# Decoder attention: four banks for score tiles, value turn in halves, float32r masks, first layer norm with z by ScalarE

**Profiler page.** One profiled execution on the slowest core, in us unless ns is written; L12 is line 12 of the kernel. 1 busy time (PEld: TensorE's weight loads), 2 busy tenths in 40 slices (PEclk: granted clock), 3 DMA queues, 4 the chain that ended last, 5 costly groups with the idle time before them and its releaser, 6 DMA issues. The chain is left out here.

```text
span 1749.8 us, 20683 instructions
## 1 busy us (share of the span) xinstructions
PE 1570.9 (90%) x6848; PEld 1048.5 (60%) x6848; DVE 1316.8 (75%) x1911; ACT 949.2 (54%) x1719; POOL 646.8 (37%) x494
## 2 busy tenths in 40 slices
PE   4899999999999999999999998577899777888999
PEld 3566776676776666666666665464555455445444
DVE  7878878788788788788788775784677588678881
ACT  3455555555555655655655554344468776667630
POOL 1346466556556565565565645302110100000000
PEclk9999999999999999999999999788879656998999
DMA  4101111111111111110100100414352200010120
GB/s 180 32 25 49 37 48 37 37 49 37 38 47 37 49 38 35 49 49 25 56 30 25 49 13 25 165 60 89 88 72 44 93 1 1 0 37 13 38 83 36
DMA packets 30816, 83.66 MB, mean 48 GB/s; under 512 B 5990, under 2 KB 7288, under 8 KB 30456
## 3 DMA queue, kind: packets, MB, share of 16 engines
q1 hardware_dynamic: 30712, 82.35, 16.4%
HBM read 69.75 MB, written 12.58 MB: 47 GB/s over the span
## 5 line engine op out<-in xcount | busy, mean ns | idle before, releaser
L578 DVE SCALAR_TENSOR_TENSOR acc<-pj,sc_o,acc 128x1024 f32<-128x1024 f32 x222 | 281.6, 1280 | 92.2 <-PE pj L716 90.3
L684 POOL TENSOR_TENSOR prob<-prob,inv_total 128x512 f32<-128x512 f32 (+3 forms) x256 | 179.3, 722 | 337.2 <-DVE inv_total L623 337.2
L578 DVE SCALAR_TENSOR_TENSOR q_acc<-pj,sc_q,q_acc 128x1024 f32<-128x1024 f32 x194 | 249.1, 1284 | 49.0 <-PE pj L716 46.3
L716 PE MATMUL pj<-ctx_hi,w_o 128*128 128x512 f32 x512 | 228.9, 447 | 2.4 <-ACT w_o L454 1.1
L716 PE MATMUL pj<-zT_hi,w_q 128*128 128x512 f32 x512 | 224.6, 439 | 3.9 <-PEq L147 3.1
L716 PE MATMUL pj<-zT_lo,w_q 128*128 128x512 f32 x512 | 203.1, 397 | 0.0
L716 PE MATMUL pj<-ctx_lo,w_o 128*128 128x512 f32 x512 | 201.7, 394 | 0.0
L761 PE MATMUL ps<-kT,qT 128*128 128x512 f32 (+3 forms) x512 | 184.5, 442 | 14.0 <-ACT prob L513 12.0
L513 ACT ACTIVATE prob<-ps,low_max 128x512 f32<-128x512 f32 (+3 forms) x256 | 134.3, 527 | 95.5 <-DVE low_max L616 92.1
L787 PE MATMUL pv<-probT,v 128*128 128x512 f32 (+3 forms) x512 | 179.0, 433 | 0.6 <-DVE ctx_lo L627 0.6
L503 ACT ACTIVATE probT<-pt 128x512 f32<-128x512 f32 (+3 forms) x256 | 111.6, 436 | 78.8 <-PE pt L775 73.6
(11 more groups left out here) (345 smaller groups left out, 3180.6 us busy)
## 6 DMA issues: line engine op xcount, KB each, us to landing
raw_q<-in_w_q SPq DMA_DIRECT2D x32, 512.0 KB, 3.5
raw_o<-in_w_o SPq DMA_DIRECT2D x32, 512.0 KB, 3.6
x_ring<-qk_kept SPq DMA_DIRECT2D x64, 128.0 KB, 5.1
ln_x<-in_x SPq DMA_DIRECT2D x8, 512.0 KB, 6.5
raw_kv<-in_w_k SPq DMA_DIRECT2D x8, 512.0 KB, 3.6
raw_kv<-in_w_v SPq DMA_DIRECT2D x8, 512.0 KB, 3.6
x<-in_x SPq DMA_DIRECT2D x8, 512.0 KB, 7.1
x_kept<-x SPq DMA_DIRECT2D x8, 512.0 KB, 3.5
```

The source lines that it names most:

```text
L578: dve.scalar_tensor_tensor(out=to, in0=pj[U.slot(h, kind, n)][:], scalar=col(kind, h, n), in1=to, op0=ALU.mult, op1=ALU.add).then_inc(evac ...
L684: pool.tensor_tensor(prob[:, k % PROBS, 0:w], prob[:, k % PROBS, 0:w], inv_total[:, n:n + 1].to_broadcast([P, w]), ALU.mult).then_inc(norm ...
L716: ins = pe.matmul(pj[U.slot(h, kind, n)][:, b * S:(b + 1) * S], lhs[:, n * P:(n + 1) * P], part[:, b * S:(b + 1) * S], start=m == 0, stop= ...
```

**Timings so far.**

| | before |
|---|---|
| median of three runs | 1755.88 us |
| the profiled execution's own time | 1751.88 us |
| its span, first to last instruction | 1749.8 us |
| mean granted clock of TensorE | 0.941 of full |
| busy: TensorE / VectorE / ScalarE / GpSimd | 1570.9 / 1316.8 / 949.2 / 646.8 us |
| attention loop, first score of head 0 to first score of head 31 | 71.7 to 1068.8 us |

**Computes.**

```python
q = _dequant_matmul(hidden_states, qw_q, scales_q)   # 32 heads of 128
k = _dequant_matmul(hidden_states, qw_k, scales_k)   # 8 heads of 128, each for 4 query heads
v = _dequant_matmul(hidden_states, qw_v, scales_v)
q = _apply_rope(q, cos, sin); k = _apply_rope(k, cos, sin)
scores = jnp.einsum('bhqd,bhkd->bhqk', q, k) / math.sqrt(HD)
scores = jnp.where(causal[None, None], scores, jnp.finfo(scores.dtype).min)
attn = jax.nn.softmax(scores.astype(jnp.float32), axis=-1)
ctx = jnp.einsum('bhqk,bhkd->bhqd', attn, v)
return _dequant_matmul(ctx, qw_o, scales_o)
```

**Patch.** Score tile n goes to the bank named by `SCORE_IN[n]`: `ps0, ps1, pt, ps0, ps1, ps0, pv, ps1`, and waits for the exponential of the last tile in the same `ps` bank (`score_before`), or, in `pt` and `pv`, for the end of the head before. The first transposes into `pt` and the first value product into `pv` wait for the exponential of the tile that lay there. The value turn runs its batches at places 14 and 16, their copies at 15 and 17. Mask and identity of the mask product are float32r. In the layer norm z is ScalarE's (Identity with scale and shift), the roots are taken for two tiles at a time, and the Newton step for two tiles, with one operation more for the shift. In head 0 a K unit moves from place 8 to 3 and F units from 3 to 6 and from 6 to 8; its value products, swap and conversion are shifted by a place or so. `C_V0` is 9, as `C_KV0` is, so that line changes nothing.

```diff
@@ -46,24 +46,28 @@
 C_WKV = 19
-T_V = 17
-C_V = 18
+T_V = 14
+C_V = 15
 F_K = 8
...
-FIRST = ('Q', 'Q', 'Q', 'F', 'Q', 'Q', 'F', 'Q', 'K', 'Q', 'Q', 'F', 'F', 'K', 'K', '', '', 'K', '', '')
+FIRST = ('Q', 'Q', 'Q', 'K', 'Q', 'Q', 'F', 'Q', 'F', 'Q', 'Q', 'F', 'F', 'K', 'K', '', '', 'K', '', '')
+SCORE_IN = ('ps0', 'ps1', 'pt', 'ps0', 'ps1', 'ps0', 'pv', 'ps1')
+T_V2 = 16
+C_V2 = 17
 R_AT = 1
+C_V0 = 9
 R_FROM = 1
...
 P_Q = 6
-PV_FIRST = {15: (0, (0, 1)), 16: (0, (2,)), 17: (0, (3,)), 18: (1, (0, 1, 2, 3))}
+PV_FIRST = {15: (0, (0,)), 16: (0, (1, 2)), 17: (0, (3,)), 18: (1, (0, 1, 2, 3))}
 HI_FIRST = {17: 0, 18: 1}
...
 FV_T = 13
-FV_C = 14
-C_SWQ_FIRST = 14
-C_WQ_FIRST = 17
+FV_C = 15
+C_SWQ_FIRST = 13
+C_WQ_FIRST = 16
 FK_PRO = 19
@@ -174,10 +178,11 @@
         mask = sb("mask", [P, P], BF16, att)
+        mask_r, ident_r = sb("mask_r", [P, P], F32R, att), sb("ident_ra", [P, P], F32R, att)
         eps = sb("eps", [P, 1], F32, att)
         early = Early(nc, att)
-        layernorm_in(nc, a, acc, zT_hi, zT_lo, ident, ident_bf, mask, eps, early)
-        attention_loop(nc, a, acc, zT_hi, zT_lo, ident, ident_bf, mask, early)
+        layernorm_in(nc, a, acc, zT_hi, zT_lo, ident, ident_bf, mask, mask_r, ident_r, eps, early)
+        attention_loop(nc, a, acc, zT_hi, zT_lo, ident, ident_r, mask_r, early)
     return acc, ident, ident_bf
@@ -228,7 +233,7 @@
-def layernorm_in(nc, a, acc, zT_hi, zT_lo, ident, ident_bf, mask, eps, early):
+def layernorm_in(nc, a, acc, zT_hi, zT_lo, ident, ident_bf, mask, mask_r, ident_r, eps, early):
@@ -247,12 +252,12 @@
         r = sb("ln_r", [P, NT])
-        t = sb("ln_t", [P, NT])
+        t, shift = sb("ln_t", [P, NT]), sb("ln_shift", [P, NT])
         pt = ctx.enter_context(nc.psum_tensor("ln_pt", [P, 4, 512], F32))
...
         made, var_ready, sd_ready = sem("ln_made"), sem("ln_var"), sem("ln_sd_ready")
-        chain, z_ready, turned, hi_done, lo_done = (sem(f"ln_{n}") for n in
-                                                    ("chain", "z_ready", "turned", "hi", "lo"))
+        chain, r_ready, z_ready, turned, hi_done, lo_done = (sem(f"ln_{n}") for n in
+                                                             ("chain", "r_ready", "z_ready", "turned", "hi", "lo"))
         ctx.callback(lambda: retire(nc, used))
@@ -275,6 +280,8 @@
             pool.tensor_copy(ident_bf[:], ident[:]).then_inc(made, 1)
+            pool.tensor_copy(ident_r[:], ident[:]).then_inc(made, 1)
+            pool.tensor_copy(mask_r[:], mask[:]).then_inc(made, 1)
             pool.memset(acc[:], 0.0).then_inc(made, 1)
@@ -294,19 +301,12 @@
-            def normalise(i):
-                c = slice(i, i + 1)
-                var = mv[:, i, 1:2]
-                dve.wait_ge(sd_ready, i + 1)
-                link(dve.reciprocal(r[:, c], sd[:, c]))
-
-                link(dve.tensor_scalar(t[:, c], var, LN_EPS, r[:, c], ALU.add, ALU.mult))
-                link(dve.tensor_scalar(t[:, c], t[:, c], r[:, c], -0.5, ALU.mult, ALU.mult))
-                link(dve.tensor_scalar(t[:, c], t[:, c], 1.5, r[:, c], ALU.add, ALU.mult))
-                if i >= 2:
-                    dve.wait_ge(turned, 2 * (i - 1))
-                dve.tensor_scalar(z[:, i % 2, :], x[:, i, :], mv[:, i, 0:1], t[:, c],
-                                  ALU.subtract, ALU.mult).then_inc(z_ready, 1)
+            def finish(i):
+                c = slice(i, i + 2)
+                dve.wait_ge(sd_ready, i // 2 + 1)
+                rsqrt_newton(dve, link, r[:, c], sd[:, c], mv[:, c, 1], t[:, c], LN_EPS)
+                dve.scalar_tensor_tensor(out=shift[:, c], in0=mv[:, c, 0], scalar=-1.0, in1=t[:, c],
+                                         op0=ALU.mult, op1=ALU.mult).then_inc(r_ready, 1)
@@ -317,29 +317,51 @@
             stats(0)
-            for i in range(NT):
-                if i + 1 < NT:
-                    stats(i + 1)
-                normalise(i)
-                if i:
-                    low(i - 1)
+            stats(1)
+            stats(2)
+            finish(0)
+            stats(3)
+            for i in range(2, NT, 2):
+                if i + 2 < NT:
+                    stats(i + 2)
+                finish(i)
+                low(i - 2)
+                if i + 3 < NT:
+                    stats(i + 3)
+                low(i - 1)
+            low(NT - 2)
             low(NT - 1)
...
         def _(act):
+            def root(i):
+                act.wait_ge(var_ready, i + 2)
+                act.activation(sd[:, i:i + 2], mv[:, i:i + 2, 1], ACT.Sqrt, bias=eps[:]).then_inc(sd_ready, 1)
+
+            def high(i):
+                for h in range(2):
+                    u = 2 * i + h
+                    act.wait_ge(turned, u + 1)
+                    act.activation(zT_hi[:, 4 * h:4 * h + 4, i * P:(i + 1) * P],
+                                   pt[:, u % 4, :].rearrange("p (k c) -> p k c", c=P),
+                                   ACT.Copy).then_inc(hi_done, 1)
+
             act.wait_ge(made, 3)
-            for i in range(NT + 1):
-                if i < NT:
-                    act.wait_ge(var_ready, i + 1)
-                    act.activation(sd[:, i:i + 1], mv[:, i, 1:2], ACT.Sqrt, bias=eps[:]).then_inc(sd_ready, 1)
+            root(0)
+            for i in range(NT):
+                if i % 2 == 0:
+                    act.wait_ge(r_ready, i // 2 + 1)
+                if i >= 2:
+                    act.wait_ge(turned, 2 * (i - 1))
+                act.activation(z[:, i % 2, :], x[:, i, :], ACT.Identity, bias=shift[:, i:i + 1],
+                               scale=t[:, i:i + 1]).then_inc(z_ready, 1)
+                if i % 2 == 0 and i + 2 < NT:
+                    root(i + 2)
+                if i:
+                    high(i - 1)
                 early.convert_first(act, i)
-                if i:
-                    for h in range(2):
-                        u = 2 * (i - 1) + h
-                        act.wait_ge(turned, u + 1)
-                        act.activation(zT_hi[:, 4 * h:4 * h + 4, (i - 1) * P:i * P],
-                                       pt[:, u % 4, :].rearrange("p (k c) -> p k c", c=P),
-                                       ACT.Copy).then_inc(hi_done, 1)
+            high(NT - 1)
+            early.convert_first(act, NT)
@@ -356,7 +378,7 @@
-def attention_loop(nc, a, acc, zT_hi, zT_lo, ident, ident_bf, mask, early):
+def attention_loop(nc, a, acc, zT_hi, zT_lo, ident, ident_r, mask_r, early):
     with ExitStack() as ctx:
@@ -400,6 +422,18 @@
         spare_added, q_whole = sem("spare_added"), sem("q_whole")
+
+        score = [{"ps0": ps[0], "ps1": ps[1], "pt": pt, "pv": pv}[name] for name in SCORE_IN]
+
+        def score_before(k):
+
+            h, n = divmod(k, len(TILES))
+            if SCORE_IN[n] in ("pt", "pv"):
+                return 0
+            for m in range(k - 1, -1, -1):
+                if SCORE_IN[m % len(TILES)] == SCORE_IN[n]:
+                    return m + 1
+            return 0
@@ -463,8 +497,8 @@
-            def copy_v(to, count):
-                for b in range(B):
+            def copy_v(to, count, batches=range(B)):
+                for b in batches:
                     due(act, vt_done, count + b)
@@ -510,14 +544,14 @@
                         due(act, t_done, k - PROBS + 1)
-                        act.activation(prob[:, k % PROBS, 0:w], ps[n % 2][:, 0:w], ACT.Exp,
+                        act.activation(prob[:, k % PROBS, 0:w], score[n][:, 0:w], ACT.Exp,
                                        bias=low_max[:, n:n + 1], scale=-1.0,
...
                         convert(w_o, raw_o, ld_o, h * 16, w_o_ready)
-                    if h > 0 and i == C_KV0 and has_kv(h) and j % 2 == 0:
+                    if h > 0 and i == (C_V0 if j else C_KV0) and has_kv(h) and j % 2 == 0:
@@ -542,8 +576,8 @@
                         copy_v(v[:, 0, :], 1)
-                    if i == C_V and j == REP - 1 and has_kv(h):
-                        copy_v(v[:, (g + 1) % 2, :], g * 2 + 3)
+                    if i in (C_V, C_V2) and j == REP - 1 and has_kv(h):
+                        copy_v(v[:, (g + 1) % 2, :], g * 2 + 3, (int(i == C_V2),))
                     if units.get(i, ("", 0))[0] == "O" and on_scalar(h, *units[i]):
@@ -613,7 +647,7 @@
                         due(dve, s_done, h * NTL + n + 1)
-                        dve.tensor_reduce(low_max[:, n:n + 1], ps[n % 2][:, 0:(qt + 1) * P],
+                        dve.tensor_reduce(low_max[:, n:n + 1], score[n][:, 0:(qt + 1) * P],
                                           AX.X, ALU.min).then_inc(max_done, 1)
@@ -720,8 +754,8 @@
-            def turn_v(src, free_copied, free_t, evac):
-                for b in range(B):
+            def turn_v(src, free_copied, free_t, evac, batches=range(B)):
+                for b in batches:
                     due(pe, v_copied, free_copied + b)
@@ -756,12 +790,19 @@
                             pe.wait_ge(kT_ready, 1)
-                        due(pe, exp_done, k - 1)
```

(20 more changed lines are left out.)

**Effect.** Change in run time: -1.7%.

| | before | after |
|---|---|---|
| median of the runs | 1757.06 us (4 runs) | 1724.01 us (4 runs, 1719.87 to 1724.34) |
| the profiled execution's own time | 1751.88 us | 1724.34 us |
| its span | 1749.8 us | 1722.1 us |
| first projection product | 41.87 us | 37.56 us |
| first score of head 0 | 71.66 us | 67.38 us |

The ratio of the two is 0.9834, with a 95% interval of 0.9808 to 0.986. The forecast was 1727, with a range of 1716 to 1741. The row on which the working can be checked best is the sixth: at the first score of head 31 the changed kernel is 29.3 us ahead. The sum was 28.6, of which 0.5 is head 31's own and lies behind this mark, so 28.1 is to be held against the 29.3.

A forecast was written before the change was run, and what follows sets the result against it. TensorE's queue was taken to bound the attention loop, VectorE the first layer norm. Gains of 16.1 + 6.3 + 0 + 3.2 + 3.0 = 28.6 us, off a 1755.9 us median, gave 1727 us, range 1716 to 1741.

The forecast's parts named there:

- four banks, heads 1 to 30: Attention loop: the stop at tile 2's score goes, 0.52 us per head, 16.1 us over 31 heads.
- four banks, head 31: Last head of the attention loop, counted like the others: the stop at tile 2 goes, 0.5 us.
- value turn in halves: Seven heads that transpose the next values: a 0.9 us stop for ScalarE's bank copy goes, 6.3 us, bounds 5 and 8.
- float32r masks: 256 mask products change type; the slot stays the following weights' load, 0 us, bounds -1 and +26.
- first layer norm: Stage ahead of the loop: z moves from VectorE to ScalarE, ending at 36.9 instead of 40.15, 3.2 us.
- head 0: First head: 1.5 us from tile 2's wait and 1.5 from the K unit moved to place 3; 3.0 us, bounds 1 and 4.
- Rivals 1 and 6: Attention loop: VectorE's late evictions return the gain, or tile 3 waits in tile 2's place; 1735 to 1743 us; together 0.12.
- Tile 2's stop: Each head: tile 2's score starts 0.41 us late behind tile 0's exponential, plus 0.11 of bared weight load; together 0.52.
- Margins: Attention loop: exponentials of tiles 0 and 6 end 1.1 us before tile 3 and the first value product need them.
- rivals, 3 and 4: Mask products run as two plain float32 passes (+26 us, 1753), or their longer load shows (23, 1750); 0.03 each.
- The walk: First layer norm: stepping through VectorE's and ScalarE's queues with durations, ending at about 36.9 instead of 40.15 us.

The follow-up runs named there:

- a_banks: Kernel before with only the four banks for score tiles and their waits: 1728.06 us, ratio 0.9869.
- b_halves: Kernel before with only the value turn split into two halves at separate places: 1743.7 us, ratio 0.9954.
- c_masks: Kernel before with only mask and identity of the mask product in float32r: 1750.7 us, ratio 0.9991.
- d_norm: Kernel before with only the new first layer norm, z on ScalarE: 1747.01 us, ratio 0.9979.
- fk3: Changed kernel with VectorE's making of the next group's finished keys moved from place 8 to 3: 1718.88 us, ratio 0.9791.
- three_banks: Changed kernel with three score banks, tile 6 no longer in `pv`: 1719.84 us, ratio 0.9801.
- old_first: Changed kernel with all of head 0's tables as before: 1721.65 us in one execution.
- first_only: Changed kernel with head 0's new order of units, but its value products, swap and conversion at their old places: 1720.82 us in one execution.
- wait_back: Changed kernel with four banks, but tile 2's score again waits for tile 0's exponential: 1739.36 us, ratio 0.9914.

**Why the prediction was right.**

| term | predicted | measured | by |
|---|---|---|---|
| four banks, heads 1 to 30 | 15.6 | 15.8 | a_banks, 17.3 less head 0's 1.45 and 0.1 at its first score |
| four banks, head 31 | 0.5 | 1.3 | 36.6 and 35.3 us, b_halves and d_norm against a_banks and after |
| value turn in halves | 6.3 | 6.4 | b_halves, 7 x 0.92 |
| float32r masks | 0 | 0 | c_masks, 1.90 and 1.91 from score to score |
| first layer norm | 3.2 | 4.3 | first projection, after and d_norm |
| head 0 | 3.0 | 3.05 | 34.51 - 31.46; 1.45 banks, 1.5 order |
| sum | 28.6 | 30.6 | 29.3 at the first score of head 31, and 1.3 behind; the rows, from different kernels, add up to 30.9 |

- *What bounds.* The loop's length is TensorE's queue. Taking away one stop of 0.5 us per head and putting it back moved every head by that much, and VectorE kept its 0.24 us of idle time. Rivals 1 and 6 did not come about. In head 31 the same banks brought 1.3 us where the period of a plain head gave 0.52: its units are missing, and the prediction took it for a head like the others.
- *Tile 2's stop* was priced from two rows, a late start of 0.41 and a bared load of 0.11. Head 5, head 7 and heads 28 to 30 got 0.51 to 0.52 shorter in `a_banks`, and the mean of heads 1 to 30 is 15.8 / 30 = 0.53.
- *Margins.* Tile 3 and the first value product were each given 1.1 us; 1.12 and 1.14 were measured.
- *Masks.* The price was bounded by the slot of 0.12 and by the row of 0.18 for a float32r product with a mask; both rivals, 3 and 4, would have shown 0.1 us more from score to score, and it is 0.01 less.
- *The layer norm is the term that was mis-sized most*, by 1.1 us, and it stayed inside its bounds of 1 and 5. The mechanism was as told: the first z at 10.2, ScalarE as the bound at the end, 7.0 per pair where 7.2 was said. The walk took z and conversions at their durations in ScalarE's queue. What follows each of them starts 0.11 to 0.13 earlier than that; the five from 24.68 on that have a successor make 0.6, and the one full pair, 7.02 instead of 7.2, makes 0.2. That is 0.8 of the 1.1 between the walk's end, 36.9, and ScalarE's, 35.8. The rest isn't shown row by row; two copies in a row took 0.96 (25.81 to 26.77) where 1.0 to 1.1 was reckoned, which goes the same way.
- *Head 0* came out right in both of its halves, the 1.5 for tile 2 (1.45) and the 1.5 for the unit moved (1.41). In the profiled execution the clock didn't fall in head 0; where it did, in other kernels, head 0 lasted 0.7 to 1.4 us longer for it, and the prediction had no term for that.
- *The whole time.* The forecast started from a median of 1755.9; the four runs now shown give 1757.06, and the profiled one is faster than each of them. 33.05 us lie between the medians and 27.54 between the profiled executions. Neither number is the change's alone, and that the forecast came within 3 us of the median is in part luck. The stretch behind the first score of head 31 lasted 674.5 to 685.4 us, although only head 31 differs in it. In the profiled execution after, it was 1.6 us longer than before, while head 31 in it was 2.1 us shorter (1.3 by the banks, and 0.8 because the clock had fallen to 0.74 over 6 us there in the kernel before); so 3.7 us were lost behind head 31, in a program that is the same. The windows over the stretch, before, in `a_banks` and in `fk3`, show the clock and the length, but not one in proportion to the other:

```profile
1068.80:1749.80 681.00, 564.23 (x2365) 338.58 (x2363) 467.75 (x875) 369.31 (x603) 52.09 (x61) 0.85 0.20 53
```

```profile
1051.50:1725.90 674.40, 558.92 (x2365) 335.22 (x2363) 466.00 (x875) 368.66 (x603) 52.03 (x61) 0.86 0.21 54
```

```profile
1038.60:1723.90 685.30, 566.98 (x2365) 342.22 (x2363) 468.51 (x875) 369.29 (x603) 52.13 (x61) 0.85 0.20 53
```

  With the same 2365 records TensorE is busy for 559 to 567 us there. So slower products can account for at most 8 of the 11 us; what sets when the clock falls in one run and not in another wasn't tried.

**What to carry to other kernels.**

Where one engine's queue bounds a loop, list its stops in one period, and in the first and last ones apart, and ask of each whose buffer it is: a bank that stands empty at that moment does away with the stop at no cost, provided that the next user of every bank it touches has a margin that can be read from the rows. Walk an engine's queue with distances of starts, not with durations (ScalarE's z and conversions, 1.24 and 1.07 us long, were 0.11 to 0.13 us shorter that way), and count what a moved instruction delays at its new place (`fk3`). Measure small changes at marks inside the kernel, since a stretch that the change doesn't touch scattered here by 11 us.

**What the hardware showed that I had not expected.**

Behind one idle time of 1.9 us at the start of head 0, TensorE went on at full clock in the kernels before, after, `a_banks`, `b_halves`, `c_masks` and `three_banks`, and at a mean granted clock of 0.63 to 0.67 for 4 us in `old_first`, `first_only`, `d_norm`, `wait_back` and `fk3`, which cost 1.3 to 1.4 us where nothing hid it. The fall came in five of the seven kernels with the shorter layer norm, whose head 0 starts 4 to 5 us earlier, and in none of the four with the old one. So it may go with that earlier start, with the run, or with something ahead of it that one profile per kernel doesn't separate; this stays open.
